# First taps of six Q turns on ScalarE, a new order of steps, and filler products among the joins

## What was changed

ScalarE makes the first tap (the product with the last of the four weights) of Q's turns 2 to 7, and GpSimd, which made it before, then starts with the second tap of these turns. `POOL_DONE` replaces the fixed count of seven GpSimd operations per turn. The lists of all engines but the DMA queue's have a new order behind V's projections: ScalarE loads its tables and stages V's turns at other places, GpSimd places the blocks later and lifts them earlier, and VectorE takes `kq.0` ahead of `YX.0.0`. TensorE's list gets `warm.6`, `warm.3` and `warm.4`.

```diff
@@ -39,34 +39,33 @@
         proj.K.6 proj.K.7 kT.0 proj.Q.0 kU.0 gram.0.0 gram.0.1 kT.1 kU.1 proj.Q.1 gram.1.0 gram.1.1 kU.2 kT.2
         gram.2.0 gram.2.1 kT.3 proj.Q.2 kU.3 gram.3.0 proj.Q.3 gram.3.1 proj.Q.4 eg.0 eg.1 eg.2 proj.Q.5
         proj.Q.6 proj.Q.7 proj.V.0 proj.V.1 proj.V.2 proj.V.3 qT.0 proj.V.4 proj.V.5 proj.V.6 proj.V.7 qT.1
-        proj.Z.0 proj.Z.1 proj.Z.2 proj.Z.3 LM.0.0 LM.0.1 MY.0.0 MY.0.1 kq.0 vT.0.0 qT.2 vT.0.1 kq.1 LM.1.0
-        LM.1.1 LM.0.2 LM.0.3 MY.1.0 MY.1.1 MY.0.2 MY.0.3 kq.2 vT.1.0 LM.1.2 LM.1.3 vT.1.1 MY.1.2 vT.2.0 ye.0
-        vT.2.1 ye.1 MY.1.3 qT.3 kq.3 total st.0 st.1 kS.0 ye.2 eg.3 kS.1 vT.3.0 vT.3.1 yo.0 yo.1 o.0 o.1 ye.3
-        st.2 st.3 kS.2 kS.3 oT.0 oT.1 yo.2 yo.3 o.2 o.3 out.0 oT.2 out.1 oT.3 out.2 out.3""",
+        proj.Z.0 proj.Z.1 proj.Z.2 proj.Z.3 LM.0.0 LM.0.1 MY.0.0 kq.0 MY.0.1 vT.0.0 vT.0.1 kq.1 qT.2 LM.1.0
+        LM.1.1 LM.0.2 warm.6 LM.0.3 MY.1.0 MY.1.1 MY.0.2 MY.0.3 vT.1.0 kq.2 warm.3 LM.1.2 LM.1.3 warm.4 MY.1.2
+        vT.1.1 ye.0 vT.2.0 ye.1 kq.3 MY.1.3 vT.2.1 total st.0 qT.3 st.1 ye.2 kS.0 kS.1 eg.3 vT.3.0 vT.3.1 yo.0
+        yo.1 o.0 o.1 ye.3 st.2 st.3 kS.2 kS.3 oT.0 oT.1 yo.2 yo.3 o.2 o.3 out.0 oT.2 out.1 oT.3 out.2 out.3""",
     "scalar": """
         xnT gates proj.K.0 proj.K.1 proj.K.2 at.0 at.1 gcb.0 at.2 proj.K.3 at.3 gcb.1 gcb.2 proj.K.4 gcb.3
         silu_set silu.K.0 proj.K.5 proj.K.6 silu.K.1 silu.K.2 proj.K.7 silu.K.3 silu.K.4 proj.Q.0 kT.0 kC.0 kU.0
         kU.1 proj.Q.1 kT.1 silu.K.5 kC.1 silu.K.6 silu.K.7 kT.2 kU.2 kC.2 kT.3 kU.3 kC.3 proj.Q.2 proj.Q.3
-        proj.Q.4 pack.3.0 xp exp_set eg.0 proj.Q.5 proj.Q.6 proj.Q.7 proj.V.0 proj.V.1 kroot.0 silu_set silu.Q.0
-        silu.Q.1 tap.2.0 proj.V.2 proj.V.3 silu.Q.2 tap.2.1 tap.2.2 tap.2.3 silu.Q.3 proj.V.4 proj.V.5 exp_set
-        eg.1 eg.2 egl kroot.1 qT.0 proj.V.6 proj.V.7 tap.2.4 tap.2.5 tap.2.6 silu_set z.0 tap.2.7 z.1 z.2 z.3
-        silu.Q.4 place.3 place.2 LM.0.0 LM.0.1 qT.1 silu.Q.5 silu.Q.6 MY.0.0 silu.V.0 silu.Q.7 silu.V.1 MY.0.1
-        wsum.0 vT.0.0 vT.0.1 qT.2 LM.1.0 LM.1.1 silu.V.2 LM.0.2 LM.0.3 wsum.1 silu.V.3 MY.0.2 MY.1.0 MY.0.3
-        MY.1.1 LM.1.2 silu.V.4 LM.1.3 silu.V.5 vT.1.0 vT.1.1 vT.2.0 MY.1.2 wsum.2 vT.2.1 MY.1.3 st.0 silu.V.6
-        qT.3 st.1 silu.V.7 exp_set eg.3 yo.0 yo.1 vT.3.0 vT.3.1 o.0 o.1 fac.0 st.2 fac.1 st.3 oT.0 oT.1 yo.2
-        yo.3 o.2 fac.2 o.3 fac.3 oT.2 oT.3""",
+        tap.0.2 tap.0.3 proj.Q.4 pack.3.0 tap.0.4 xp exp_set eg.0 proj.Q.5 tap.0.5 proj.Q.6 proj.Q.7 tap.0.6
+        tap.0.7 kroot.0 silu_set silu.Q.0 proj.V.0 proj.V.1 tap.2.0 proj.V.2 proj.V.3 silu.Q.1 tap.2.1 tap.2.2
+        silu.Q.2 silu.Q.3 exp_set proj.V.4 proj.V.5 eg.1 eg.2 tap.2.3 tap.2.4 proj.V.6 tap.2.5 proj.V.7 tap.2.6
+        kroot.1 qT.0 egl silu_set z.0 z.1 place.3 z.2 z.3 place.2 tap.2.7 LM.0.0 LM.0.1 silu.Q.4 silu.Q.5
+        silu.Q.6 silu.Q.7 silu.V.0 qT.1 MY.0.0 silu.V.1 wsum.0 MY.0.1 vT.0.0 vT.0.1 LM.1.0 LM.1.1 qT.2 silu.V.2
+        LM.0.2 LM.0.3 wsum.1 silu.V.3 MY.0.2 MY.1.0 MY.1.1 MY.0.3 LM.1.2 vT.1.0 LM.1.3 silu.V.4 silu.V.5 MY.1.2
+        vT.1.1 wsum.2 vT.2.0 vT.2.1 MY.1.3 st.0 silu.V.6 st.1 silu.V.7 qT.3 exp_set eg.3 yo.0 yo.1 vT.3.0 vT.3.1
+        o.0 o.1 fac.0 st.2 fac.1 st.3 oT.0 oT.1 yo.2 yo.3 o.2 fac.2 o.3 fac.3 oT.2 oT.3""",
     "vector": """
         xnT gate_ins gates gc proj.K.0 proj.K.1 proj.K.2 proj.K.3 proj.K.4 proj.K.5 proj.K.6 proj.K.7 knorm.0
         gram.0.0 gram.0.1 knorm.1 gram.1.0 gram.1.1 knorm.2 gram.2.0 gram.2.1 knorm.3 gram.3.0 gram.3.1 pack.3.1
-        pack.3.3 blocks sub.0.31 flip.1 flip.0 proj.V.0 proj.V.1 proj.V.2 YX.0.0 kq.0 kq.1 YX.0.1 proj.V.3
-        proj.V.4 proj.V.5 kq.2 YX.0.2 YX.0.3 proj.V.6 proj.V.7 ye.0 ye.1 kq.3 total kS.0 kS.1 ye.2
-        below.0 digits.0 fac.0 ye.3 fac.1 o.0 o.1 kS.2 kS.3 below.1 digits.1 fac.2 o.2 fac.3 o.3
-        below.2 digits.2""",
+        pack.3.3 blocks sub.0.31 flip.1 flip.0 proj.V.0 proj.V.1 proj.V.2 kq.0 YX.0.0 kq.1 YX.0.1 proj.V.3
+        proj.V.4 proj.V.5 YX.0.2 kq.2 YX.0.3 proj.V.6 proj.V.7 ye.0 kq.3 total ye.1 kS.0 ye.2 kS.1 below.0
+        digits.0 fac.0 ye.3 fac.1 o.0 o.1 kS.2 kS.3 below.1 digits.1 fac.2 o.2 fac.3 o.3 below.2 digits.2""",
     "gpsimd": """
-        clear fours rows.0 rows.1 rows.2 rows.3 preset masks.0 masks.1 masks.2 masks.3 consts proj.Q.0
-        proj.Q.1 pack.0.0 pack.0.1 pack.0.2 pack.0.3 pack.1.0 pack.1.1 pack.1.2 pack.1.3 pack.2.0 pack.2.1
-        pack.2.2 pack.2.3 pack.3.2 proj.Q.2 proj.Q.3 proj.Q.4 proj.Q.5 proj.Q.6 kroot.0 proj.Q.7 place.0 kp.0
-        lift.0 lift.1 kp.1 kp.2 kroot.1 place.1 kp.3""",
+        clear fours rows.0 rows.1 rows.2 rows.3 preset masks.0 masks.1 masks.2 masks.3 consts proj.Q.0 proj.Q.1
+        pack.0.0 pack.0.1 pack.0.2 pack.0.3 pack.1.0 pack.1.1 pack.1.2 pack.1.3 pack.2.0 pack.2.1 pack.2.2
+        pack.2.3 pack.3.2 proj.Q.2 proj.Q.3 proj.Q.4 proj.Q.5 proj.Q.6 proj.Q.7 kroot.0 lift.0 lift.1 kp.0
+        place.0 kp.1 place.1 kroot.1 kp.2 kp.3""",
     "sync": """
         small load.K.0 load.K.1 load.K.2 load.K.3 load.Q.0 wo.0 load.Q.1 load.Q.2 wo.1 load.Q.3 load.V.0
         load.V.1 load.V.2 load.V.3 load.Z.0 load.Z.1 load.Z.2 load.Z.3 ffn.0 ffn.1 ffn.2 wo.2 wo.3""",
@@ -147,6 +146,9 @@
 FIRST_TAPS = turns_in(ACT_STEPS, "tap")
 FIRST_TAPS[K] = turns_in(ACT_STEPS, "proj")[K]
 N_TAPS, N_POOL_TAPS = 6, 7
+POOL_DONE = {}
+for b in POOL_TURNS[Q]:
+    POOL_DONE[b] = max(POOL_DONE.values(), default=0) + N_POOL_TAPS - (b in FIRST_TAPS[Q])
 
 
 def silus(s, g):
@@ -364,7 +366,7 @@
         def convolved(engine, s, b):
 
             if b in POOL_TURNS[s]:
-                engine.wait_ge(pool_taps, N_POOL_TAPS * (POOL_TURNS[s].index(b) + 1))
+                engine.wait_ge(pool_taps, POOL_DONE[b])
             else:
                 engine.wait_ge(taps_done[s], N_TAPS * (DVE_TURNS[s].index(b) + 1))
 
@@ -437,23 +439,30 @@
 
             def convolve(s, b):
 
-                at, pair = N_POOL_TAPS * POOL_TURNS[s].index(b), slice(2 * b, 2 * b + 2)
-                turn = STAGED.index((s, b))
-                acc = chan_q[:, pair, :]
-                pool.wait_ge(staged, turn + 1)
-                for back in range(TAPS):
+                pair, acc, turn = slice(2 * b, 2 * b + 2), chan_q[:, 2 * b:2 * b + 2, :], STAGED.index((s, b))
+                before = max((POOL_DONE[i] for i in POOL_TURNS[s][:POOL_TURNS[s].index(b)]), default=0)
+                at = POOL_DONE[b] - 2 * (TAPS - 1)
+
+                def times(back, to):
                     first = TAPS - 1 - back
-                    dst = shifted[:, (back + 1) % 2] if back else acc
-                    if back == 1 and at:
-                        pool.wait_ge(pool_taps, at)
-                    if back == 3:
-                        pool.wait_ge(pool_taps, at + 3)
-                    pool.tensor_tensor(dst, raw_q[:, pair, first:first + P],
+                    pool.tensor_tensor(to, raw_q[:, pair, first:first + P],
                                        w_conv[:, s, pair, first:first + 1].broadcast_to([P, 2, P]),
                                        ALU.mult).then_inc(pool_taps, 1)
-                    if back:
-                        pool.wait_ge(pool_taps, at + 2 * back)
-                        pool.tensor_tensor(acc, acc, dst, ALU.add).then_inc(pool_taps, 1)
+
+                if b in FIRST_TAPS[s]:
+                    pool.wait_ge(first_tap[s], FIRST_TAPS[s].index(b) + 1)
+                else:
+                    pool.wait_ge(staged, turn + 1)
+                    times(0, acc)
+                for back in range(1, TAPS):
+                    made = shifted[:, (back + 1) % 2]
+                    if back == 1 and before:
+                        pool.wait_ge(pool_taps, before)
+                    if back == 3:
+                        pool.wait_ge(pool_taps, at + 2)
+                    times(back, made)
+                    pool.wait_ge(pool_taps, at + 2 * back - 1)
+                    pool.tensor_tensor(acc, acc, made, ALU.add).then_inc(pool_taps, 1)
 
             def pack(g, b):
 
@@ -486,7 +495,7 @@
             select(upper[:], 0, [[1, P]], -1, ALU.is_ge, 0.0)
             last_of = {"rows": (rows_ready, 2), "masks": (masked, 1), "kroot": (fk_ready, 2), "kp": (kp_ready, 1), "pack": (gathered[0], 1),
                        "fours": (fours_step, N_FOURS), "preset": (y_preset, 3), "consts": (consts_ready, 3),
-                       "clear": (m_cleared, 1), "proj": (pool_taps, N_POOL_TAPS)}
+                       "clear": (m_cleared, 1)}
 
             def settle(i):
 
@@ -496,6 +505,9 @@
                     return
                 if before[0] == "lift":
                     pool.wait_ge(lifted[before[1]], 2)
+                    return
+                if before[0] == "proj":
+                    pool.wait_ge(pool_taps, POOL_DONE[before[2]])
                     return
                 done, per = last_of[before[0]]
                 pool.wait_ge(done, per * sum(1 for step in POOL_STEPS[:i] if step[0] == before[0]))
```

## The program it belongs to

```python
def block(x):                              # x: (4, 256, 256)
    h = layernorm(x)
    q, k, v, z = split(h @ W_qkvz)         # 16 heads of 128 each
    b_gate, a = split(h @ W_ba)
    q, k, v = silu(causal_conv(cat(q, k, v), conv_weight))   # 4 taps for each channel
    beta, g = sigmoid(b_gate), -exp(A_log) * softplus(a + dt_bias)
    # q, k: l2-normalised, q scaled by 1/sqrt(128); gc: running sum of g in a chunk
    T = strict_lower(-(k*beta) @ k.T * exp(gc_i - gc_j))
    inv = inverse(I - T)
    u, w = inv @ (v*beta), inv @ (k*beta*exp(gc))
    # scan over the chunks with state S:
    #   v_new = u - w @ S
    #   o = (q*exp(gc)) @ S + lower_incl(q @ k.T * exp(gc_i - gc_j)) @ v_new
    #   S = S*exp(gc_last) + (k*exp(gc_last - gc)).T @ v_new
    o = norm_weight * rms_normed(o) * silu(z)
    x = x + layernorm(o @ W_out)
    # feed-forward: ternary W_up, W_gate, W_down (scale = mean |W|, digits -1, 0, 1)
    f = (silu(layernorm(x) @ up) * (layernorm(x) @ gate)) @ down
    return x + layernorm(f)
```

## The kernel as it stood

| | |
|---|---|
| time, median of 3 runs | 150.14 us (150.12 to 150.62) |
| profiled execution, its time and its span | 150.7 us, 149.0 us |
| TensorE busy | 134.9 us (91%), mean granted clock 0.966 |
| VectorE busy | 121.4 us (82%) |
| ScalarE busy | 115.3 us (77%) |
| GpSimd busy | 75.1 us (50%) |
| chain that ended last | TensorE 47%, ScalarE 36%, VectorE 9% |
| Z's products, first join on TensorE | from 67.65 us, from 74.65 us |

### Its profile

The page is one execution under the profiler, slowest core; times in us unless marked ns, Lnnn a source line. Parts: engine busy times, 40 slices in busy tenths (PEclk is TensorE's granted clock), DMA queues, the critical chain, the costliest instruction groups (busy, mean ns, idle before and its releaser), DMA issues.

```text
span 149.0 us, 3325 instructions; the slowest of 8 cores (147.5 to 149.0 us)
## 1 busy us (share of the span) xinstructions
PE 134.9 (91%) x1084; PEld 118.8 (80%) x1084; DVE 121.4 (82%) x365; ACT 115.3 (77%) x347; POOL 75.1 (50%) x124
## 2 busy tenths in 40 slices
PE   7899999798999999999559999779999999999990
PEld 7878786597998888843159999579999999888980
DVE  0637998899699999999999579999469698497663
ACT  3134799999996569999999999999788955721981
POOL 7743999459988999999970490840011000000000
PEclk9999999999999999999985699968999999999999
DMA  3792762733103755451008980000044000000000
GB/s 113 166 310 84 225 204 24 265 138 67 74 4 141 165 177 170 129 156 56 0 0 284 235 328 7 0 4 0 2 133 154 1 0 4 0 0 0 4 0 35
DMA packets 3888, 14.38 MB, mean 97 GB/s; under 512 B 416, under 2 KB 928, under 8 KB 3488
## 3 DMA queue, kind: packets, MB, share of 16 engines
q1 hardware_dynamic: 3872, 14.17, 31.3%
HBM read 14.04 MB, written 0.13 MB: 95 GB/s over the span
## 4 chain that ended last, share of the span: by engine, by line
PE 47%; ACT 36%; DVE 9%; issue 4%; DMA 2%; DVEq 0%; ACTq 0%
PE work L636 9%; PE proj L602 8%; PE pair L636 8%; DVE chan_k L361 5%; PE proj L820 5%; ACT chan_v L907 4%; PE proj L636 4%; ACT L1046 3%; PE work L654 3%; ACT ffn_low L1111 2%; DMA x_sb<-in_x 2%; ACT chan_k L907 2%; ACT raw_v L919 2%; ACT L1048 2%; ACT Lneg L1002 2%
## 5 line engine op out<-in xcount | busy, mean ns | idle before, releaser
L602 PE MATMUL proj<-yo,w_raw 128*128 128x256 f32 (+1 forms) x192 | 37.8, 348 | 1.5 <-DVE chan_k L361 1.4
L602 PEld LDWEIGHTS proj<-yo,w_raw 128*128 128x128 f32 x192 | 31.4, 190 | 6.0 <-DVE chan_k L361 2.4
L361 DVE SCALAR_TENSOR_TENSOR chan_v<-raw_v,small,chan_v 128x255 f32<-128x255 f32 (+2 forms) x48 | 23.0, 551 | 0.1
L361 DVE SCALAR_TENSOR_TENSOR chan_k<-proj,small,chan_k 128x255 f32<-128x255 f32 (+2 forms) x48 | 19.0, 474 | 1.2 <-ACT chan_k L907 1.1
L479 POOL TENSOR_TENSOR chan_q<-chan_q,eg 128x512 f32<-128x512 f32 x4 | 7.5, 1876 | 23.5 <-PE pair L654 12.5
L456 POOL TENSOR_TENSOR chan_q<-chan_q,shifted 128x256 f32<-128x256 f32 x24 | 17.6, 733 | 1.9
L451 POOL TENSOR_TENSOR shifted<-raw_q,small 128x256 f32<-128x256 f32 x24 | 14.9, 622 | 0.0
L1172 DVE TENSOR_TENSOR pair<-prod,pair 128x110 f32<-128x110 f32 (+30 forms) x56 | 12.2, 260 | 0.2
L1167 DVE TENSOR_TENSOR prod<-lb,pair 128x110 f32<-128x110 f32 (+30 forms) x56 | 12.0, 251 | 0.3
L907 ACT ACTIVATE chan_k<-proj,small 128x256 f32<-128x256 f32 x16 | 6.6, 472 | 3.6 <-PE proj L602 3.6
L602 PE MATMUL proj<-w_raw,yo 128*128 128x512 f32 x16 | 7.6, 605 | 1.3 <-ACT zs L1057 1.1
(11 more groups left out here) (297 smaller groups left out, 381.7 us busy)
## 6 DMA issues: line engine op xcount, KB each, us to landing
w_raw<-in_w_pieces SPq DMA_DIRECT2D x16, 512.0 KB, 4.3
ffn_raw<-in_w_ffn SPq DMA_DIRECT2D x3, 1024.0 KB, 11.2
w_o<-in_w_out SPq DMA_DIRECT2D x4, 512.0 KB, 4.8
x_sb<-in_x SPq DMA_DIRECT2D x1, 256.0 KB, 3.5
small<-in_small SPq DMA_DIRECT2D x1, 144.5 KB, 3.2
out<-x_sb SPq DMA_DIRECT2D x1, 128.0 KB, 1.7
```

What stands on the lines that cost most here:

```text
L361: engine.scalar_tensor_tensor(out=acc, in0=src, scalar=w_conv[:, s, h, TAPS - 1 - back:TAPS - back], in1=acc, op0=ALU.mult, op1=ALU.add).t ...
L602: ins = pe.matmul(ps, a, b, start=(i == 0), stop=(i == len(terms) - 1))
```

## Expected

ScalarE, then TensorE from 97 us, were taken to set the end, VectorE being as full. ScalarE 0.5, clock 1.65, less fillers 0.8, plus waits 0.4 gave 1.75 us gained: 148.4 us, range 147.2 to 150.1.

## Timing with the edit

The kernel needs nearly the same time, 0.39% less.

| | before | changed |
|---|---|---|
| time, median of 20 runs | 150.38 us | 149.9 us |
| ratio to before, 95% interval | | 0.9961 (0.9947 to 0.9974) |
| profiled execution: its time, its span | 150.7 us, 149.0 us | 150.15 us, 148.4 us |
| ScalarE busy | 115.3 us | 119.0 us |
| GpSimd busy | 75.1 us | 70.6 us |

The kernel became 0.39% faster, by the ratio 0.6 us of 150.4, where 1.75 us were forecast. The cores of the changed kernel's execution: span, mean clock.

The account below looks back on a forecast made before the run.

Parts of the forecast that it names:

- The low clock at 98 to 102 us was worth 1.65 us: TensorE, always busy and on the chain there, ran at 0.50 and 0.67 of full clock; full clock would save 1.65 us.
- not by much more: VectorE, relieved of up to 2 us of idle time before the kq reads, could follow the gain, but hardly beyond it.
- The earlier reads of kq take up to 2 us of VectorE's idle time away: Reading kq earlier would remove up to 2 us of VectorE's idle time, 0.67 and 1.77 us before two reads.
- The fillers hold the clock: Thirteen filler products on TensorE were aimed at the low clock between 98 and 102 us; full clock there saves 1.65 us.
- The fillers cost 0.8 us: Thirteen fillers on TensorE at 0.13 us each, 1.7 us in all, about half in idle time: minus 0.8 us.
- the prediction's strongest way to the slower side: Fillers fall between joins ScalarE awaits, the clock drops anyway, six push LM.0.3's copies: 151.5 us; chance of slower 0.09.
- ScalarE is 0.5 us ahead: Near 56 us, six turns' first taps cost ScalarE 3.2 us but fill or replace waits, leaving it about 0.5 us ahead.
- Waits at the joins, 0.4 us: The new order shortens waits at the joins, for a gain of some 0.4 us.
- GpSimd loses six products; neither was awaited for long: GpSimd sheds six products of 0.6 us, so Q's last turns and FFN's loads come sooner; neither was awaited for long.

## Looking back

### Why the prediction was wrong: right in the sign, three times too large

The forecast was 148.4 us (147.2 to 150.1); 149.9 lies in the range, but the gain was 0.6 us and not 1.75.

**Main cause of the outcome.** The change made the kernel 0.39% faster (ratio 0.9961), and it did so by the new order of the joins (the `LM` and `MY` products) together with the taps moved to ScalarE: without any fillers the changed kernel had a ratio to before of 0.9946, without only the six in front of LM.0.3 0.9931. Neither half makes the kernel faster alone: the old order with the taps moved was slower (1.0047), the old kernel with the new joins equal (0.9994), the whole new order with the taps left on GpSimd 1.0031 (0.9995 to 1.0067). What ties them is GpSimd working beside VectorE. With all taps on GpSimd and the new joins, VectorE's first 18 taps of V took 12.71 us on the slowest core, the read of kq.0 (the first group's products of keys and queries) came at 85.8 us, TensorE waited 1.52 us for its bank at LM.1.1, and the clock was at its lower level for the joins behind it. With the taps on ScalarE these taps took 8.53 us, kq.0 was read at 82.2 us, and that wait was gone. It is a matter of the worst cores: the long wait stood on two of eight cores with the new joins alone and on three with the whole new order. On cores that were low from about 77 to 84 us TensorE came late itself, and the joins took 33.6 to 33.9 us with the taps on either engine; on cores with two short stretches they took 34.2 to 34.4 us before, 33.6 with the new joins and 32.8, on one core, with the taps moved as well. The Trainium skill, page "SBUF — State Buffer", section "SBUF: two separate sides", says that VectorE instructions with two SBUF inputs and GpSimd instructions that read SBUF take turns at a shared pair of ports, and that the one which comes second blocks. The trace agrees: the same 18 taps (both inputs in SBUF) took 7.84, 8.51, 9.39 and 12.71 us with GpSimd busy for 0.87, 2.67, 3.78 and 10.20 us beside them. No run changed GpSimd's work beside the taps and nothing else, so this link is read from the durations and not tested by itself.

**The low clock at 98 to 102 us was worth 1.65 us: wrong, the largest error.** The stretch did go, as forecast. But I took it that TensorE, always busy there, set the end alone. VectorE's last taps ran until 103.3 us beside it, and its ye.0 was ready at 104.11 us, where TensorE took it at 104.78: an earlier TensorE could win at most 0.67 us there. Over the cores of that execution the stretch cost 0.3 to 0.7 us, from the first join to the turning of V's last group: 34.93 to 35.35 us with it and 34.62 on a core without, where TensorE did wait 0.18 us for ye.0. The prediction even said that VectorE could follow "not by much more", and then did not lower the term.

**The earlier reads of kq take up to 2 us of VectorE's idle time away: wrong.** The two waits went from 0.67 and 1.77 us to 0.19 and 2.66 us, more in sum than before. VectorE reached ye.0 0.94 us earlier all the same, as its 48 taps of V took 21.35 us and not 22.98.

**The fillers hold the clock: true of them, but they were not needed.** With no filler at all no core was low at 96 to 102 us, nor was any in the old kernel with the new joins alone or with the fillers alone; before, three of eight were. The average low time of a core fell from 8.6 to 5.8 us by the new order and the taps. The fillers brought it to 4.8 us, worth 0.5 us at double speed.

**The fillers cost 0.8 us: too high for most cores, and wrong in the place.** I had half of them in idle time. The six in front of LM.0.3 stood between joins that ScalarE awaited: 0.90 us from start to start, and a new wait of 0.83 us on ScalarE. The four in front of MY.1.2 took 0.67 us. On cores that were low from about 77 to 84 us the joins took 34.3 us with fillers and 33.8 to 33.9 without, a net cost of 0.4 to 0.5 us; on a core with two short stretches 33.5 and 32.8 us, 0.7. The times alone, 0.9961 with fillers and 0.9946 without, do not settle it. Put into the kernel before, the same fillers cost 0.5 to 0.7 us there and made it slower (1.0054). This was half of the prediction's strongest way to the slower side.

**ScalarE is 0.5 us ahead: wrong.** A turn's first tap took 0.60 us, not 0.54, so six cost 3.6 us; 0.86 us of the 4.30 us of waiting stayed, as the taps pushed the staging of Q and with it V's products. The load of the silu table near 70 us starts at 69.97 us on average over the cores, before and after. Up to there the taps cost 0.5 to 0.8 us, and V's new order gave 0.2 to 0.5 back; kernels that are the same up to that load differ by 0.3 us in it.

**Waits at the joins, 0.4 us: the direction was right and the size too small.** On cores that were low from about 77 to 84 us the time from the first join to the turning of V's last group went from 34.6 us to 33.8 to 33.9 us without fillers, 0.7 to 0.8 us, the largest gain of all there. On cores with two short stretches it was 1.4 to 1.5 us, half of it by the moved taps.

**"GpSimd loses six products; neither was awaited for long": wrong in the conclusion.** Nobody waited for Q's turns, but VectorE's taps were slowed by the work on them, and that set the reads of kq. Only there do the moved taps pay.

**The slowest core.** The forecast was read from one core's clock. The low stretches lie at other times on each core, and the time is that of the worst. In the changed kernel's execution two cores still had a second one, from about 89 to 93 us; core 2, one of them, ended at 148.2 us beside core 6 with none at all at 146.5. The slowest, core 3, had one stretch only, but reached the first join 0.5 us after core 2.

Summed by what was measured: joins' order with the taps -0.75 us, the late stretch -0.3 to -0.7, fillers +0.5, ScalarE 0: -0.5 to -1.0 us, of which the time shows -0.6. On the slowest core of the changed kernel the way from the first join to the turning of V's last group was 1.03 us shorter than on that of the kernel before (34.32 against 35.35), and it began 0.37 us later.

### What to carry to other kernels

Before a stretch of low clock is priced, look for a core of the same execution that does not have it, and compare how long both take for the same work, not only where they end: here that showed 0.3 to 0.7 us for a term of 1.65. Filler products belong where nobody waits for TensorE's next result; here six in front of a result that ScalarE awaited took 0.90 us, and about 0.5 us of it came back when they were taken out. When work leaves an engine off the chain, ask which instructions of its neighbour it slowed: here GpSimd's lighter load was worth more to VectorE's taps than to anyone who waited for GpSimd.

### What the runs showed of the hardware that was not expected

The granted clock of TensorE fell at different times on the eight cores of one execution of one program: in the changed kernel core 3 was low from about 77 to 84 us, core 0 only from 77 to 81, core 6 never, and their spans were 148.4, 146.9 and 146.5 us.

VectorE's taps of V, 128 x 255 with both inputs in SBUF, took 0.40 to 0.48 us each as a rule, and up to 1.5 us in the stretch in which GpSimd worked beside them; its taps of K, which read PSUM, stayed between 0.467 and 0.484 us, though GpSimd was busy then too.

A kernel with fewer low stretches was not the faster one: the fillers alone brought the average low time from 8.6 to 7.6 us and the kernel 0.54% up.
